# Attention softmax: ScalarE reads two of three score banks itself, with negated maxima as biases

### What does this kernel compute?

```python
scores = jnp.einsum('bqhd,bkhd->bhqk', q, k) / jnp.sqrt(jnp.float32(D_K))
p = jax.nn.softmax(scores, axis=-1)
ctx = jnp.einsum('bhqk,bkhd->bqhd', p, v)
...
x = x + jnp.tanh(g_xattn[2]) * L2_xattn(layernorm(x), ctx_1024, ...)
```

### Which lines change?

With `BIASED = 2`, for the first two banks of a tile (ten heads) VectorE stores the negated maximum and subtracts nothing. ScalarE reads each of these ten heads from PSUM in a pass of its own (128 rows x 77), with the negated maximum as bias, and writes the exponential into `probs`; the third bank goes the old way. The bank is released by ScalarE (`scores_read`) instead of VectorE (`scores_taken`), and the first sum of `N` waits for `scores_read`.

```diff
+BIASED = 2
+        def taken(pe, n):
+            k, c = divmod(n, 3)
+            if c < BIASED:
+                pe.wait_ge(scores_read, BIASED * k + c + 1)
+            else:
+                pe.wait_ge(scores_taken, (3 - BIASED) * k + c - BIASED + 1)
...
                 elif kind == "X":
                     k = nth(*item) - 1
+                    r = k % 3
+                    if k >= 3:
+                        act.wait_ge(pt_full, 3 * (k - 2))
+                    for c in range(BIASED):
+                        act.wait_ge(max_ready, BIASED * k + c + 1)
+                        for h in range(*HEADS[c]):
+                            at = SK * (h - HEADS[c][0])
+                            ins = act.activation(probs[:, r, SK * h:SK * h + SK], bank(item[1:], c)[:, at:at + SK],
+                                                 ACT.Exp, bias=mx[:, r, h:h + 1])
+                        ins.then_inc(scores_read, 1)
                     for c, (k0, k1) in enumerate(HALVES):
-                        act.wait_ge(scores_taken, 3 * k + 2 + c)
-                        act.activation(probs[:, k % 3, k0:k1], probs[:, k % 3, k0:k1],
-                                       ACT.Exp).then_inc(exp_ready, 1)
+                        k0 = max(k0, SK * HEADS[BIASED][0])
+                        if k0 < k1:
+                            act.wait_ge(scores_taken, (3 - BIASED) * k + 2 + c - BIASED)
+                            act.activation(probs[:, r, k0:k1], probs[:, r, k0:k1], ACT.Exp).then_inc(exp_ready, 1)
...
                     for c, (h0, h1) in enumerate(HEADS):
                         dve.wait_ge(scores_full, 3 * k + c + 1)
+                        if c == 0 and k >= 3:
+                            dve.wait_ge(scores_read, BIASED * (k - 2))
                         ins = dve.tensor_reduce(mx[:, r, h0:h1], bank(item[1:], c)[:, 0:SK * (h1 - h0)]
-                                                .rearrange("p (h k) -> p h k", k=SK), AX.X, ALU.max)
+                                                .rearrange("p (h k) -> p h k", k=SK), AX.X, ALU.max,
+                                                negate=c < BIASED)
+                        if c < BIASED:
+                            ins.then_inc(max_ready, 1)
...
-                    for c, (h0, h1) in enumerate(HEADS):
+                    for c, (h0, h1) in list(enumerate(HEADS))[BIASED:]:
                         dve.tensor_tensor(
...
                     for c, (k0, k1) in enumerate(HALVES):
-                        dve.wait_ge(exp_ready, 2 * k + 1 + c)
+                        if BIASED < 2:
+                            dve.wait_ge(exp_ready, 2 * k + 1 + c)
+                        elif c == 0:
+                            dve.wait_ge(scores_read, BIASED * (k + 1))
+                        else:
+                            dve.wait_ge(exp_ready, k + 1)
...
                         if n >= 4:
-                            pe.wait_ge(scores_taken, n - 3)
+                            taken(pe, n - 4)
```

More of the change, by code:

```diff
@@ L437, in build @@
         exp_ready = sem("exp_ready")
+        max_ready = sem("max_ready")
+        scores_read = sem("scores_read")
         rden_ready = sem("rden_ready")
@@ L1343, in _ @@
                             pe.wait_ge(ld_small, 64)
-                            pe.wait_ge(scores_taken, 3 * nth("S", 1, U - 1, UT - 1))
+                            for c in range(3):
+                                taken(pe, 3 * (nth("S", 1, U - 1, UT - 1) - 1) + c)
                             pe.wait_ge(pt_copied, 3 * nth("T", 1, U - 1, UT - 1))
@@ L1376, in _ @@
                         pe.wait_ge(w3_split, 4)
-                        pe.wait_ge(scores_taken, 3 * nth("S", 3, U - 1, UT - 1))
+                        for c in range(3):
+                            taken(pe, 3 * (nth("S", 3, U - 1, UT - 1) - 1) + c)
                     def share(e):
```

### Where does the old version spend its time?

One profiled execution on the slowest core, in us unless ns is written; L12 is line 12 of the kernel. 1 busy time (PEld: TensorE's weight loads), 2 busy tenths in 40 slices (PEclk: granted clock), 3 DMA queues, 4 the chain that ended last, 5 costly groups with the idle time before them and its releaser, 6 DMA issues.

```text
span 606.5 us, 6310 instructions
## 1 busy us (share of the span) xinstructions
PE 495.2 (82%) x2060; PEld 341.3 (56%) x2060; DVE 406.2 (67%) x939; ACT 230.8 (38%) x449; POOL 199.7 (33%) x133
## 2 busy tenths in 40 slices
PE   4867678789888999899898995885686678999894
PEld 3545455557666666555564662564554446677572
DVE  3989988977775454362555338787988976743454
ACT  3341554435534343364342432443442345302102
POOL 3215633353432325224242224552143334400001
PEclk9986999979997999899997998997987979899998
DMA  8900000000000000000003000000000000000000
GB/s 324 400 4 0 1 1 1 0 1 1 2 0 1 0 2 0 0 1 18 1 1 138 1 0 1 1 0 2 1 1 0 0 1 1 1 0 1 0 2 35
DMA packets 3055, 14.27 MB, mean 24 GB/s; under 512 B 720, under 2 KB 1104, under 8 KB 2640
## 3 DMA queue, kind: packets, MB, share of 16 engines
q1 hardware_dynamic: 2016, 12.97, 5.4%
q10 hardware_dynamic: 1008, 0.91, 0.5%
HBM read 13.35 MB, written 0.52 MB: 23 GB/s over the span
## 4 chain that ended last, share of the span: by engine, by line
PE 53%; DVE 27%; ACT 10%; issue 6%; POOL 2%; DMA 1%; POOLq 0%; SPq 0%; DVEq 0%; ACTq 0%
PE TB L1362 9%; PE SC L1236 7%; PE MB L1265 5%; DVE mx L954 4%; PE SC L1337 4%; PE SC L1336 4%; PE SC L1335 4%; DVE probs L960 4%; ACT probs L691 3%; PE TB L1252 3%; PE SC L1399 2%; PE SC L1401 2%; PE SC L1400 2%; ACT PT L702 2%; DVE PT L1100 2%
## 5 line engine op out<-in xcount | busy, mean ns | idle before, releaser
L572 POOL TENSOR_TENSOR probs<-probs,rden 128x1232 f32<-128x1232 f32 x32 | 72.3, 2258 | 163.1 <-DVE rden L974 163.1
L1100 DVE SCALAR_TENSOR_TENSOR PT<-SC,col,PT 128x512 f32<-128x512 f32 x64 | 48.0, 749 | 80.7 <-ACT PT L748 61.6
L1236 PE MATMUL SC<-Kp,xnT 128*128 128x385 f32 (+1 forms) x192 | 92.8, 595 | 6.3 <-ACT xnT L685 2.9
L1252 PE MATMUL TB<-sqw,probs 128*128 128x128 f32 x320 | 50.6, 293 | 47.5 <-ACT PT L702 34.8
L691 ACT ACTIVATE probs<-probs 128x770 f32<-128x770 f32 x64 | 42.2, 710 | 99.7 <-DVE probs L960 99.7
L1362 PE MATMUL TB<-PT,w 128*128 128x512 f32 x128 | 69.0, 621 | 10.6 <-DVE PT L1100 10.6
L1265 PE MATMUL MB<-PT,Vp 128*128 128x256 f32 (+1 forms) x320 | 74.8, 391 | 0.0
L1335 PE MATMUL SC<-x_part,w_hi 128*128 128x512 f32 x128 | 73.8, 576 | 0.0
L1252 PEld LDWEIGHTS TB<-sqw,probs 128*128 128x128 f32 x320 | 37.2, 145 | 64.1 <-ACT PT L702 42.4
L748 ACT ACTIVATE PT<-SC,col 128x512 f32<-128x512 f32 x64 | 43.9, 687 | 74.8 <-PE SC L1337 74.8
L1265 PEld LDWEIGHTS MB<-PT,Vp 128*128 128x128 f32 (+1 forms) x320 | 63.4, 199 | 14.4 <-issue 6.0
(11 more groups left out here) (186 smaller groups left out, 768.1 us busy)
## 6 DMA issues: line engine op xcount, KB each, us to landing
w<-w_in SPq DMA_DIRECT2D x1, 4096.0 KB, 15.1
kv<-kv_in SPq DMA_DIRECT2D x4, 512.0 KB, 8.1
w<-w_in SPq DMA_DIRECT2D x1, 2048.0 KB, 19.6
kv<-w_in SPq DMA_DIRECT2D x1, 2048.0 KB, 7.6
sqw<-sqw_in SPq DMA_DIRECT2D x1, 808.0 KB, 12.4
x<-x_in SPq DMA_DIRECT2D x1, 512.0 KB, 3.8
out<-x SPq DMA_DIRECT2D x2, 256.0 KB, 2.0
row<-row_in ACTq DMA_DIRECT2D x1, 378.5 KB, 6.8
```

The lines of the kernel that those rows point to most:

```text
L572: pool.tensor_tensor(pv, pv, rden[:, k % 3, :].rearrange("p (h a) -> p h a", a=1) .broadcast_to([P, H, SK]), ALU.mult).then_inc(probs_read ...
L1100: dve.scalar_tensor_tensor(out=gg[:, j % 2, :], in0=SC[2 * (j % 2)][:, :], scalar=col[:, bass.ds(e * 2 * FT + (COL["b1"][0] + j), 1)], in1 ...
L1236: ins = pe.matmul(dst, q, Kp[l % 2][:, u * B // U, SK * h0:SK * h1], start=True, stop=not masked)
L1252: ins = pe.transpose(TB[n % 2][0:m, P * (c - c0):P * (c - c0) + P], probs[:, k % 3, k0:k0 + m], ident)
```

### How long did it take before?

| | us |
|---|---|
| time, median of 3 runs | 608.83 |
| runs | 608.53, 608.83, 611.72 |
| span of the profiled execution | 606.5 |
| TensorE busy | 495.2 (82%) |
| VectorE busy | 406.2 (67%) |
| ScalarE busy | 230.8 (38%) |
| GpSimd busy | 199.7 (33%) |

### Faster or slower?

The edit cost 1.4% of the run time.

| | before | after |
|---|---|---|
| median of 9 runs, us | 608.93 | 619.26 |
| lowest, highest, us | 606.2, 612.36 | 613.48, 621.03 |
| span of the profiled execution, us | 606.5 | 611.6 |
| VectorE busy, us | 406.2 | 379.2 |
| ScalarE busy, us | 230.8 | 276.0 |

The ratio is 1.0136, 95% interval 1.0106 to 1.0167: slower by 6.5 to 10.2 us, 8.3 us in the middle. (The two medians lie 10.3 us apart; here and in the experiments a gain or loss in us is the ratio times the median of before.) The profiled execution of after took 613.48 us, its lowest time. Its span is 5.1 us longer than that of before, at nearly the same granted TensorE clock (0.928, before 0.926).

The account below looks back on a forecast made before the run. No single engine was taken as the limit in attention: waits alternate between VectorE, ScalarE and TensorE. Per unit -0.8 + 1.4 us, cut to +0.2, gave +3 us over sixteen units: 612 us, between 598 and 623.

Parts of the forecast that it names:

- The price of a pass: ScalarE's biased exponential passes of 77 elements in the attention stages: estimated to follow each other every 0.21 us.
- The forecast's way to a faster kernel: Biased passes at only 0.13 us: exponentials-first tiles save 1.1 us, copies-first lose 0.6; about 598 us; faster had chance 0.34.
- The loss behind the copies: Tiles where ScalarE copies the older tile first: exponentials take 2.7 us instead of 1.31, 1.4 us more.
- The gain in the other tiles: Tiles whose exponentials come ahead of the older tile's copies: 3.2 us instead of 3.97, 0.8 us saved.
- 0.5 + 2.1 + 0.6: Exponentials-first tile, us: wait for the first maximum, ten passes of 77 elements, one pass of 462; together 3.2.
- The sum: Per two-tile attention unit: -0.8 + 1.4 us, less where TensorE sets the pace, about +0.2; sixteen units give +3 us.
- The late release of the banks: Copies-first tiles: two banks come free only as ScalarE reads them, holding TensorE back by up to 1 us.

### Why was the prediction right, and its sum too small?

The forecast was 612 us, slower by 3 us, between 598 and 623 us, with slower as the likeliest of three outcomes; the kernel is slower by 8.3 us (6.5 to 10.2). The main cause is the one that the forecast priced: ten short exponential passes on ScalarE, behind the older tile's copies out of PSUM. (A tile is 128 query rows with all heads; there are 32.) With the new form only in the 18 tiles whose exponentials come behind those copies, or that have no older tile, the kernel was 12.9 us slower than before; only in the 14 tiles whose exponentials come ahead of them it was 7.3 us faster. One tile of the first kind had a granted TensorE clock of 1.00 throughout, with and without the change: with the new form in the tiles of this kind alone it took 11.39 us instead of 10.01, 1.38 us more (from the denominators of the tile before it to its own). In the whole kernel a part of the loss goes with a lower TensorE clock (last point). The range was wide, so that the time lies in it says little; what the runs bear out is the direction and the mechanism.

- **The price of a pass was right.** The estimate was 0.21 us from pass to pass, from the 0.17 us between short copies plus something for the bias. The trace has ten passes in 2.27 us, 0.213 us apart, though one alone lasts 350 ns: what counts is the distance between starts. The forecast's way to a faster kernel needed 0.13 us a pass, and so was closed. The Trainium skill, "ScalarE: Activation LUTs", section "What ACT_TABLE_LOAD costs", gives 280 ns + 0.833 ns per element for a pass whose bias is read through a pointer, which for 77 elements is 344 ns, as an estimate from that page; the trace agrees with 350 ns. With the 93 ns by which that section of the Trainium skill lets passes overlap, they would start about 0.25 us apart, again an estimate; the trace shows 0.213 us, an overlap of 137 ns, and the measurement decides.
- **The loss behind the copies was right, 1.4 us per tile, and so was its path.** ScalarE needs 2.70 to 2.74 us instead of 1.31. The forecast said that VectorE's saved subtractions would only lengthen its wait: its sums wait 45.0 us for ScalarE in all, 12.0 us before. (The forecast calls these tiles the second ones of their units; they are the first ones, and both tiles in the first unit of each pair of layers. The mechanism is not touched by that, the count of tiles is.)
- **The gain in the other tiles was put too high.** The forecast had 0.8 us, by 0.5 + 2.1 + 0.6. Measured: 0.64 us until the first pass starts, 2.10 us until the next group starts, 0.66 us for it, 3.40 us in all against 3.97, so 0.57 us. In steady units the trace shows just this lead, 0.58 us a tile.
- **The sum was cut too far, and had the wrong count.** The forecast took -0.8 + 1.4 us per unit of two tiles and cut the difference to +0.2 us, for times when TensorE sets the pace, without a number for the cut; sixteen units gave +3 us, uncut they would have given +9.6. Measured are 8.3 / 16 = 0.5 us per unit, and 5.1 / 16 = 0.3 us in the two profiled executions, whose clocks are nearly equal. And there are 14 tiles that gain and 18 that lose, not sixteen of each. With the kinds of tile apart, the 14 gained 7.3 / 14 = 0.52 us each, nearly their whole 0.57, and the 18 lost 12.9 / 18 = 0.72 us each, half of the 1.4, which makes +5.6 us. That half is a mean, with the clock's part in it: in the three tiles that ran at a granted clock of 0.99 or 1.00 in every trace nearly all of the 1.4 us passed on (1.27 to 1.39), while another, at 1.00 before and after, was only 0.27 us longer, and in the last units of the attention layers the losses were no more than the gains.
- **The late release of the banks was not the main part.** The forecast added that TensorE could be held by up to 1 us. It was, for 0.78 us in one tile. But with the release alone moved behind the exponentials in the kernel before, TensorE's scores and weight loads waited 18.1 us for ScalarE (22.9 us in the full change) and the time was 0.9994 of before. In the tile with 1.38 us more for the passes the release alone made -0.08 us. In two others it made 0.6 and 0.7 us at the same clock; that it costs nothing anywhere is therefore not shown.
- **The clock was not in the sum.** Mean granted clock and time of each run after fall into two groups: three runs with 0.928 to 0.931 took 613.5 to 614.5 us, six with 0.915 to 0.921 took 618.0 to 621.0 us. The 13 runs of before that show their clock had 0.924 to 0.932, for 606.0 to 612.5 us. So at the clock of before the loss is about 3 to 5 us (613.9 against 610.6 and 608.9, the two medians of before), and two thirds of the runs lose about 6 us more at a lower clock (619.8 against 613.9). The profiled run is one of the first group; in it the stretch from 365 to 395 us, early in layers 2 and 3, was granted 0.83, where before had 0.89; of its two levels, 1.2 and 2.4 GHz, the lower one had about a third of the stretch instead of a fifth. In these two rows of the windows (stretch, its length, busy us and instructions of each engine, granted clock, DMA), before and then after, TensorE is as long busy with fewer matmuls:

```profile
365.00:395.00 30.00, 20.68 (x90) 13.77 (x89) 24.14 (x51) 11.28 (x22) 15.12 (x9) 0.89 0.00 1
```

```profile
365.00:395.00 30.00, 20.88 (x73) 12.58 (x74) 19.18 (x41) 15.30 (x52) 12.94 (x8) 0.83 0.00 1
```

Some 20.8 us of busy time hold 73 matmuls instead of 90 (their shapes are not quite the same, since the work has shifted). What the lower clock can cost shows in one tile of this stretch, whose six score matmuls are the same in the kernel before and in the kernel with the release alone moved (start us, us):

```profile
382.50 2.34 PE L1236 MATMUL SC<-Kp,xnT 128*128 128x385 f32 x6 [0.62 <-ACT xnT L685]
```

```profile
381.61 3.92 PE L1240 MATMUL SC<-Kp,xnT 128*128 128x385 f32 x6 [0.56 <-ACT xnT L685]
```

They took 2.34 us at a granted clock of 1.00 and 3.92 us at 0.59. The tile as a whole took 8.2 us there at 1.00 and 9.5 us at 0.82. The Trainium skill, "TensorE: Matmul & The Clock Gate", section "Part 1: The HAM clock gate (the "warmup" mystery)", says that how busy the engine has been sets its clock; that the runs with more waiting have the lower clock (0.915 to 0.923 for the slowest kernel here, 0.931 to 0.948 for the fastest) agrees with it. No run here changed the clock alone, so which way the cause runs, and how much of the 8.3 us it makes, stays open. That most tiles whose passes come behind the copies are longer at an equal clock too is shown (five of six, by 1.4 to 2.0 us).

That the passes themselves, and not the reading from PSUM by ScalarE, are the price shows in a further run: with two passes of 385 elements in the place of ten the kernel took 591.32 us, 0.968 of before. There the same banks are read and released by the same engine, if earlier. Its clock was higher too (0.931 to 0.948), so not all of that gain need be the passes'.

### What carries over to other kernels?

When work moves to an engine with a low busy share, look at what stands ahead of it in that engine's order, tile by tile: in the tiles where ScalarE had been idle the ten passes gained 0.57 us, in the tiles where it came late they cost 1.4 us, and the mean busy share (38%) told neither. Then count instructions and not elements: 770 elements cost 2.27 us in ten passes and 1.06 us in two. If one shift can serve several heads, as with the softmax here, whose quotient doesn't depend on it, the wide pass turns the loss into a gain, as long as the spread of the scores leaves the exponentials in range.

### What did the runs show of the hardware?

ScalarE overlaps short passes by more than a third of their length: passes of 350 ns start 213 ns apart. A bank's late release that made TensorE's scores and weight loads wait 18.1 us left the time where it was (0.9994). The changed kernel was granted a mean TensorE clock of 0.928 to 0.931 in three runs and of 0.915 to 0.921 in six, and took 613.5 to 614.5 us in the first and 618.0 to 621.0 us in the others.
